# First feed-forward half of a macaron block: order of loads, splits and outputs changed

## The chip, the cores and the metric

The kernel runs on one core of one Trainium2 chip. The metric is the device time of one execution in microseconds. The five engines have these names in the profile: PE is TensorE (PEld its weight loads), DVE is VectorE, ACT is ScalarE, POOL is GpSimd, SP is SyncE, which here issues most DMAs.

## The reference

```python
x = L0_attn_x                                   # 32 x 256 x 128, f32
x = x + 0.5 * ffn(layernorm(x), ...)            # first half: this change
x = x + attn(layernorm(x), ...)                 # 16 heads, relu features, causal
x = x + 0.5 * ffn(layernorm(x), ...)

def ffn(x):                                     # 8 experts, all of them run
    h = layernorm(x) * gamma + beta
    probs = softmax(h @ Wr + br)                # over 8 experts
    # expert 0: W1, b1, W2, b2 as they are; experts 1..7: all the same
    # perturbed W1, b1, W2, b2: the 5% of smallest magnitude times 1.8,
    # the 5% of largest magnitude times 0.2
    y0 = gelu(x @ W1 + b1) @ W2 + b2            # 128 -> 512 -> 128
    y1 = gelu(x @ W1p + b1p) @ W2p + b2p
    return probs[0] * y0 + (sum of probs[1:]) * y1
```

## The kernel before, in words

All 8192 tokens lie in SBUF as `x_all`; NT = 16 tiles of T = 512 tokens (SUB = 4 groups of 128) run through each stage, and a hidden row of 512 is cut into FC = 4 chunks of 128. Every engine has its own program, written out by hand, and they meet on semaphores; nothing reorders them.

The first feed-forward half runs as two loops. The clean loop (`clean_body`, L1319 on TensorE) takes each tile through W1 in three products of reduced precision (`mm3`, L1292: high times high, high times low, low times high), gelu on ScalarE and W2 in one full-precision product per chunk (L1327), and in the same turns it looks for the thresholds of the perturbation, bit by bit: VectorE compares all magnitudes with a trial value (L859), TensorE counts (L1277), ScalarE copies the counts, TensorE sums them, VectorE decides (L867) and proposes (L912). It also normalises the next tile (L928) and transposes it (L1289). ScalarE copies the transposed tile twice (`xnT`, and its rounded high part `xnTh`, L501), VectorE subtracts for the low part `xnTl` (`low_part`, L994), and GpSimd keeps a copy of the tile (L764), the power for the normalisation (L675) and that for the logits (L684). Logits go to `z_all`, the clean results to `ytok_all`.

Between the loops VectorE perturbs W1 and W2 (L1223), GpSimd perturbs the biases in 14 small instructions (L801 to L807), and the logits of all tiles are scaled and shifted on VectorE (L998). Then the perturbed loop (`perturbed_body`, L1360 on TensorE, L506 on ScalarE, L1023 on VectorE) runs the tiles again with the perturbed weights: VectorE splits the kept tile anew (`split_again`, L1010), W1 in three products, W2 in one full-precision product per chunk (L1368), and VectorE adds both results to `x_all`, each with its probability (L1042 from SBUF, L1019 from PSUM). GpSimd raises 2 to the logits, tile by tile (L811), and VectorE makes the probabilities of one tile per turn (L954). The last two tiles also prepare the first two tiles of the attention (normalise, transpose, project to queries, keys and values). Then come 16 tiles of attention and 16 of the second feed-forward half, where W2 is already taken in three products for six of eight chunks (L1424 to L1426).

The loads stand in SyncE's and ScalarE's queues at the start of each program (L342 to L351, L416 to L427): weights first, the tokens of tile 0 as the sixth.

## Time and profile before

| | us |
|---|---|
| median of 3 runs | 912.49 (911.39 to 914.82) |
| the profiled execution | 913.23 |
| its span | 911.5 |
| TensorE busy | 875.0 (96%) |
| VectorE busy | 696.8 (76%) |
| ScalarE busy | 569.9 (63%) |
| GpSimd busy | 444.4 (49%) |

A row of the timeline gives the start in the span, the duration, the engine, the line of the kernel, the instruction and its tiles (written tile first), and in brackets how long the engine had been idle and what ended that. Matrix products overlap in the pipe, so a record of one is longer than the distance to the next; the chain gives the distances. One full-precision product of 512 columns has two records. The granted clock is TensorE's, as a share of full speed.

### The profile page before, as it was taken

The numbers are of one execution on the slowest core, as the hardware profiler recorded it, in microseconds if no ns is written. First come the engines' busy times: TensorE is split into PE (matmuls) and PEld (weight loads), VectorE is DVE, ScalarE is ACT, GpSimd is POOL, SyncE is SP. The second block draws the span as 40 slices with busy tenths as digits, with TensorE's granted clock in tenths as the row PEclk, the third lists the DMA queues.
The fourth block names the chain that finished last, engine by engine and source line by source line (L and its number), as shares of the span: only waits on it lengthen the run. The fifth ranks groups of instructions, "written<-read, shape, count | busy, mean of one in ns | idle before, by whom it ended". The sixth has DMA issues, their size and how long they took to land.

```text
span 911.5 us, 25681 instructions
## 1 busy us (share of the span) xinstructions
PE 875.0 (96%) x8466; PEld 628.1 (69%) x8466; DVE 696.8 (76%) x1998; ACT 569.9 (63%) x1071; POOL 444.4 (49%) x504
## 2 busy tenths in 40 slices
PE   1999999999998999999999999999999999999997
PEld 1565566566665777777777777877786777777775
DVE  6888888866667778778777878887778777777774
ACT  1465666555454766666666666666546787787775
POOL 8345343799951121322112222222017888888884
PEclk9999999999999999999999999999999999999999
DMA  8200000000003344343333444444410000000000
GB/s 202 47 0 12 0 0 0 1 0 0 0 0 93 95 117 115 99 108 98 99 99 101 115 115 98 109 115 115 107 35 24 24 23 12 23 23 12 23 23 24
DMA packets 46789, 52.56 MB, mean 58 GB/s; under 512 B 8032, under 2 KB 25952, under 8 KB 46752
## 3 DMA queue, kind: packets, MB, share of 16 engines
q1 hardware_dynamic: 44736, 51.60, 21.7%
q10 hardware_dynamic: 2016, 0.47, 0.3%
q8 instruction: 22, 0.36, 0.2%
q14 instruction: 15, 0.12, 0.0%
HBM read 5.58 MB, written 4.19 MB: 11 GB/s over the span
## 4 chain that ended last, share of the span: by engine, by line
PE 85%; DVE 6%; ACT 4%; issue 2%; POOL 2%; DMA 1%; SPq 1%; POOLq 0%; DVEq 0%; ACTq 0%
PE bank L1512 13%; PE bank L1294 7%; PE bank L1545 6%; PE bank L1296 6%; PE bank L1295 6%; PE bank L1327 6%; PE bank L1523 6%; PE bank L1368 6%; PE bank L1493 4%; PE bank L1428 3%; PE bank L1548 3%; PE bank L1289 3%; PE bank L1424 2%; PE bank L1426 2%; PE bank L1425 2%
## 5 line engine op out<-in xcount | busy, mean ns | idle before, releaser
L1117 DVE TENSOR_TENSOR aw<-bank,causal 128x512 f32<-128x512 f32 x256 | 159.1, 684 | 48.5 <-PE bank L1512 47.5
L1512 PEld LDWEIGHTS bank<-qf,kf 64*128 64x128 f32 x2048 | 123.6, 189 | 19.6 <-issue 6.7
L1512 PE MATMUL bank<-qf,kf 64*128 64x128 f32 x2048 | 135.8, 279 | 1.3 <-DVE kf L1167 1.0
L548 ACT COPY aw<-bank 128x512 f32<-128x512 f32 x128 | 68.8, 590 | 76.2 <-PE bank L1523 76.2
L722 POOL TENSOR_TENSOR anTl<-xnT,anTh 128x512 fp32r<-128x512 f32 x14 | 18.0, 1287 | 192.2 <-ACT anTh L570 192.2
L531 ACT ACTIVATE qf<-bank 128x512 f32<-128x512 f32 x128 | 69.4, 595 | 51.7 <-PE bank L1493 51.6
L703 POOL TENSOR_TENSOR ez<-two,z 128x32 f32<-128x32 f32 x16 | 94.0, 5874 | 8.1 <-DVE z L1080 8.1
L811 POOL TENSOR_TENSOR ez_all<-two,z_all 128x32 f32 x16 | 86.7, 5449 | 1.0 <-DVE z_all L1007 1.0
L1545 PE MATMUL bank<-aw,v_aug 128*32 128x256 f32 x1024 | 80.2, 385 | 0.0
L1327 PE MATMUL bank<-qf,w_clean 128*128 128x512 f32 x128 | 69.7, 629 | 0.0
L1523 PE MATMUL bank<-qf,kf 64*128 64x128 f32 x1024 | 68.1, 272 | 0.0
L442 ACT ACTIVATE qf<-bank,b_clean 128x512 f32<-128x512 f32 x64 | 44.1, 690 | 31.7 <-PE bank L1296 31.7
L1063 DVE TENSOR_TENSOR qk_stack<-qf,qk_stack 128x512 fp32r<-128x512 f32 x64 | 44.8, 701 | 24.7 <-ACT qk_stack L457 24.2
L1523 PEld LDWEIGHTS bank<-qf,kf 64*128 64x128 f32 x1024 | 62.7, 188 | 0.0
L736 POOL TENSOR_TENSOR ctxnT<-ctxv,rden 128x512 f32<-128x512 f32 x15 | 19.2, 1282 | 87.8 <-DVE rden L1134 87.8
L674 POOL TENSOR_TENSOR var_eps<-mean_var,eps_tile 128x4 f32<-128x4 f32 x48 | 9.7, 202 | 105.3 <-DVE mean_var L877 105.3
L457 ACT CAST qk_stack<-qf 128x512 fp32r<-128x512 f32 x96 | 59.3, 618 | 1.6
L1368 PE MATMUL bank<-qf,w_perturbed 128*128 128x512 f32 x128 | 60.1, 592 | 0.0
L1167 DVE TENSOR_SCALAR kf<-bank 128x512 f32<-128x512 f32 x64 | 43.4, 678 | 20.0 <-PE bank L1493 17.9
L1134 DVE RECIPROCAL rden<-den 128x128 f32<-128x128 f32 x64 | 57.7, 925 | 0.8 <-DMA ctxv<-ctxT 0.8
L478 ACT ACTIVATE qf<-bank,b_perturbed 128x512 f32<-128x512 f32 x64 | 44.0, 689 | 22.2 <-PE bank L1296 20.9
L478 ACT ACTIVATE qf<-bank,b_clean 128x512 f32<-128x512 f32 x64 | 44.0, 688 | 19.4 <-PE bank L1296 17.8
(227 smaller groups left out, 2223.2 us busy)
## 6 DMA issues: line engine op xcount, KB each, us to landing
qk_stack<-qk_high SPq DMA_DIRECT2D x128, 128.0 KB, 2.7
qk_stack<-qk_low SPq DMA_DIRECT2D x128, 128.0 KB, 2.7
den<-ctxT SPq DMA_DIRECT2D x32, 128.0 KB, 2.1
ctxv<-ctxT SPq DMA_DIRECT2D x32, 128.0 KB, 2.0
out_x<-x_all SPq DMA_DIRECT2D x16, 256.0 KB, 2.3
x_all<-in_L_attn_x SPq DMA_DIRECT2D x7, 512.0 KB, 7.1
w_clean<-in_L_ffn_W SPq DMA_DIRECT2D x2, 256.0 KB, 3.9
x_all<-in_L_attn_x SPq DMA_DIRECT2D x2, 256.0 KB, 5.9
```

Of the source, the lines that this page charges most:

```text
L478: nc.scalar.activation(hid[k][:, :], H_BANK[k % (3 if e else 2)][:, :], ACT.Gelu_apprx_tanh, bias=b1c[e][:, k:k + 1]).then_inc(hid_ready, 1)
L531: nc.scalar.activation(dst[2 * (g % 2) + y][:, :], src[y][:, :], ACT.Relu).then_inc(feat_ready, 1)
L548: nc.scalar.copy(aw[g % 2][:, :, e, :, P:S], CROSS_BANK[e][:, :].rearrange("p (b y t) -> p b y t", b=NSEQ, y=2)).then_inc(cross_ready, 1)
L703: nc.gpsimd.tensor_tensor(ez[:, :, :], two[:, :, :], z[:, :, :], ALU.pow).then_inc(ez_ready, 1)
L811: nc.gpsimd.tensor_tensor(ez_all[:, bass.ds(t * SUB, SUB), :], two[:, :, :], z_all[:, bass.ds(t * SUB, SUB), :], ALU.pow).then_inc(ez_read ...
L1117: V.tensor_tensor(blocks, DIAG_BANK[b][e][:, :].rearrange("p (y k t) -> p y k t", y=2, k=2), causal[:, :].unsqueeze(1).unsqueeze(1).to_bro ...
L1294: mm(dst, wh, high[:, :], start=True, stop=False)
L1327: mm(Y_BANK[0][:, :], w2[0][:, k, :], hid[k][:, :], start=(k == 0), stop=(k == FC - 1)).then_inc(hid_used, 1)
L1368: mm(PY_BANK[:, :], w2[1][:, k, :], hid[k][:, :], start=(k == 0), stop=(k == FC - 1)).then_inc(hid_used, 1)
L1512: last = mm(DIAG_BANK[b][e][:, at:at + P], k[rows, cols], q[rows, cols], start=True, stop=True)
L1523: last = mm(CROSS_BANK[e][:, at:at + P], k[rows, b * S:b * S + P], q[rows, b * S + P:(b + 1) * S], start=True, stop=True)
L1545: mm(C_BANK[rows, b * S:(b + 1) * S], keys, scored[:, 0:S], start=(y == 0 and b == 0), stop=False, tile_position=(0, j * VW), skip_group_c ...
```

## The change

- Loads: the tokens of tile 0 first, then W1, W2, tile 1, the attention's weights, tiles 2 and 3; the columns needed early go through ScalarE's queue, the late ones through SyncE's behind the tokens. GpSimd's constants come in the order of need; those of the attention move into the clean loop.
- Start: the ranking of the biases (`rank_biases`, ten reductions on VectorE) moves behind the start of the loop, into turns 3 to 7; the transposes of the attention's weights move into the first tile.
- Clean loop: ScalarE copies the high part first; the first product waits for it alone; the low part is subtracted by GpSimd (`clean_low`), ahead of its copy for later. The bias perturbation moves ahead of GpSimd's last two turns.
- Seam: two of the logits' operations go to GpSimd; one exponential on ScalarE takes the place of the 16 powers, and VectorE makes all probabilities at once. The first perturbed chunks start ahead of the last clean transposes.
- Perturbed loop: W2 in three products of reduced precision (`perturbed_output`). Hidden chunks 0 and 2 are rounded and subtracted by GpSimd (`first_split`), chunks 1 and 3 rounded by ScalarE (`first_high`) and subtracted by VectorE (`first_low`). The output of a chunk comes three hidden chunks later; hidden chunks have four PSUM banks, and the split tokens two buffers.
- The last three perturbed tiles carry the preparation of the attention (`to_last` 2, 1, 0) instead of the last two; the last two chunks of the last tile keep the full-precision product (`whole`).

```diff
+            sp.dma_start(x[:, 0:SUB, :], x_dram[:, 0:SUB, :]).then_inc(x0_loaded, 16)
             sp.dma_start(w1[0][:, :, :], W1.rearrange("h (c f) -> h c f", c=FC)).then_inc(w1_loaded, 16)
             sp.dma_start(w2[0][:, :, :], W2.rearrange("(c f) h -> f c h", c=FC)).then_inc(w2_loaded, 16)
+            sp.dma_start(x[:, SUB:2 * SUB, :], x_dram[:, SUB:2 * SUB, :]).then_inc(x1_loaded, 16)
             sp.dma_start(wqkv_sb[:, :, :], Wqkv.rearrange("(a o) c -> o a c", a=3)).then_inc(w_loaded, 16)
             sp.dma_start(wout_sb[:, :], Wout).then_inc(w_loaded, 16)
-            sp.dma_start(wr_sb[:, :], Wr).then_inc(w_loaded, 16)
-            sp.dma_start(x[:, 0:SUB, :], x_dram[:, 0:SUB, :]).then_inc(x0_loaded, 16)
-            sp.dma_start(x[:, SUB:2 * SUB, :], x_dram[:, SUB:2 * SUB, :]).then_inc(x1_loaded, 16)
-            sp.wait_ge(cols_loaded, 16 * N_COLS)
...
-            def perturbed_body(t, before_last=False, last=False):
-                for k in range(FC):
-                    gelu(1, FC * (t + NT), k)
-                    if before_last and k == 2:
-                        act.wait_ge(xnT_kept, NT)
-                        xnT_copy(NT)
-                if before_last:
-                    act.wait_ge(cols_loaded, 16 * N_COLS)
...
+            def first_high(t, k):
+                act.wait_ge(hid_ready, FC * (t + NT) + k + 1)
+                nc.scalar.copy(fh[k][:, :], hid[k][:, :]).then_inc(first_high_act, 1)
...
+                gelu(1, q, 2)
+                if not first:
+                    perturbed_y(t - 1, 1 - par)
+                gelu(1, q, 3)
+                if to_last != 0:
+                    first_high(t, 3)
+                if first:
+                    act.wait_ge(z_all_ready, 1)
+                    nc.scalar.activation(ez_all[:, :, :], z_all[:, :, :], ACT.Exp, scale=1.0 / LOG2E).then_inc(exp_ready, 1)
...
+            def clean_low(n):
+                pool.wait_ge(xnT_ready, n + 1)
+                pool.wait_ge(xnTh_step, n + 1)
+                nc.gpsimd.tensor_tensor(xnTl[:, :], xnT[:, :], xnTh[:, :].bitcast(F32),
+                                        ALU.subtract).then_inc(xnT_split, 1)
...
             def clean_body(t):
-                second_norm(t, t, rstd2_all[:, bass.ds(t * SUB, SUB)])
-                keep_xnT(t)
                 rstd_pow(t + 1)
-
-            with pool.Fori(0, 3) as i:
-                clean_body(i)
-            pool.wait_ge(cols_loaded, 16 * N_COLS)
+                second_norm(t + 1, t + 1, rstd2_all[:, bass.ds((t + 1) * SUB, SUB)])
+                clean_low(t + 1)
+                keep_xnT(t + 1)
...
+            second_norm(0, 0, rstd2_all[:, 0:SUB])
+            bit_values(range(3, BITS))
+            keep_xnT(0)
+            clean_body(0)
+            nc.gpsimd.memset(proj_copies[:, :].bitcast(F32), 0.0).then_inc(proj_zeroed, 1)
+            clean_body(1)
+            pool.wait_ge(w2_loaded, 16)
+            matrix_scaled(0, w1)
+            clean_body(2)
+            matrix_scaled(1, w2)
+            clean_body(3)
+            nc.gpsimd.memset(v_aug[0][:, :, :], 0.0).then_inc(late_step, 1)
+            clean_body(4)
+            nc.gpsimd.memset(v_aug[1][:, :, :], 0.0).then_inc(late_step, 1)
+            clean_body(5)
+            attention_constants()
+            clean_body(6)
...
+            with pool.Fori(10, NT - 3) as i:
                 clean_body(i)
...
-            pool.wait_ge(z_all_ready, 1)
-            def powers(t):
-                nc.gpsimd.tensor_tensor(ez_all[:, bass.ds(t * SUB, SUB), :], two[:, :, :],
-                                        z_all[:, bass.ds(t * SUB, SUB), :], ALU.pow).then_inc(ez_ready, 1)
-
-            with pool.Fori(0, 7) as i:
-                powers(i)
+            with pool.Fori(NT - 3, NT - 1) as i:
+                clean_body(i)
+
+            pool.wait_ge(z_raw_ready, NT)
+            pool.wait_ge(logit_b_copied, 1)
+            pool.wait_ge(rstd2_ready, NT)
+            step = Steps(pool, z_all_step, 0)
+            step(nc.gpsimd.tensor_tensor(z_all[:, :, :], z_all[:, :, :],
+                                         rstd2_all[:, :].unsqueeze(2).to_broadcast([P, G, E]), ALU.mult))
+            nc.gpsimd.tensor_tensor(z_all[:, :, :], z_all[:, :, :],
+                                    logit_b[:, :].unsqueeze(1).to_broadcast([P, G, E]), ALU.add).then_inc(z_normed, 1)
+
+            pool.wait_ge(first_w2h, 1)
+            nc.gpsimd.tensor_tensor(pw2l[:, :, :], w2[1][:, :, :], pw2h[:, :, :].bitcast(F32),
+                                    ALU.subtract).then_inc(first_w2_split, 1)
+
+            def first_split(t, k):
+                pool.wait_ge(hid_ready, FC * (t + NT) + k + 1)
+                nc.gpsimd.tensor_copy(fh[k][:, :], hid[k][:, :]).then_inc(first_high_pool, 1)
+                if k == 0:
+                    pool.wait_ge(first_high_pool, 2 * t + 1)
+                else:
+                    pool.wait_ge(first_high_pool, 2 * t + 2)
+                nc.gpsimd.tensor_tensor(fl[k][:, :], hid[k][:, :], fh[k][:, :].bitcast(F32),
+                                        ALU.subtract).then_inc(first_low_pool, 1)
+
+            def perturbed_body(t):
+                first_split(t, 0)
+                first_split(t, 2)
+
+            pool.wait_ge(proj_placed, 16 * COPIES // 2)
+            for t in range(4):
...
-                low_part(t + 1)
...
+            def first_low(t, k):
+                dve.wait_ge(hid_ready, FC * (t + NT) + k + 1)
+                if k == 1:
+                    dve.wait_ge(first_high_act, 2 * t + 1)
+                else:
+                    dve.wait_ge(first_high_act, 2 * t + 2)
+                V.tensor_tensor(fl[k][:, :], hid[k][:, :], fh[k][:, :].bitcast(F32), ALU.subtract).then_inc(first_low_dve, 1)
+
+            def perturbed_body(t, par, first=False, third=False, to_last=None):
+                if to_last == 2:
+                    normalise(NT, 0)
+                if to_last != 0:
+                    dve.wait_ge(hid_psum, FC * (t + NT))
+                    split_again(t + 1, 1 - par)
+                if to_last == 1:
                     qk_low(0, 0)
+                if to_last == 2:
                     stats(NT + 1, 1)
-                if last:
-                    values(0, 0, CROSS_BANK[1])
+                if not first:
+                    add_clean(t)
+                first_low(t, 1)
+                if to_last == 2:
+                    split_xnT(NT, anTh, anTl)
+                if to_last == 1:
+                    qk_low(0, 1)
+                    normalise(NT + 1, 1)
+                    stats(NT + 2, 2)
+                if to_last == 0:
                     split_xnT(NT + 1, anTh, anTl)
-                    stats(NT + 2, 2)
+                else:
+                    first_low(t, 3)
+                if first:
+                    all_probabilities()
+                    dve.wait_ge(ytok_kept, NT)
+                    add_clean(t)
+                else:
+                    add_perturbed(t - 1)
+                if third:
+                    stats(NT, 0)
+                if to_last == 1:
+                    values(0, 0, X_BANK)
...
+            for c in range(FC + 1):
+                rank_biases(range(c, c + 1))
+                clean_body(3 + c)
...
+            split_again(0, 0)
+            perturb_matrix(1, w2)
+            V.tensor_copy(pw2h[:, :, :], w2[1][:, :, :]).then_inc(first_w2h, 1)
...
-                pe.wait_ge(xnT_split, t + 1)
+                pe.wait_ge(xnTh_step, t + 1)
                 hidden(0)
+                if first:
...
                 pe.wait_ge(xnT_split_again, t + 1)
                 hidden(0)
-                hidden(1)
+                if first:
+                    hidden(1)
+                    pe.wait_ge(z_raw_ready, NT)
+                    pe.wait_ge(logit_b_copied, 1)
+                    clean_transposed(NT - 1, PTOK_BANK)
+                    pe.wait_ge(ytok_kept, NT - 1)
+                    hidden(2)
+                    hidden(3)
+                    pe.wait_ge(first_w2_split, 1)
+                else:
+                    perturbed_output(t - 1, 1 - par, 1)
+                    if to_last == 2:
+                        xn_transposed(NT)
+                    hidden(1)
+                    if to_last == 1:
+                        pe.wait_ge(qk_low_ready, 1)
+                        qk_projected(0, 1)
+                    perturbed_output(t - 1, 1 - par, 2)
+                    hidden(2)
+                    if to_last == 0:
+                        pe.wait_ge(v_ready, 1)
+                        xn_transposed(NT + 1)
+                    perturbed_output(t - 1, 1 - par, 3)
+                    hidden(3)
+                perturbed_output(t, par, 0)
...
+            def perturbed_output(t, par, k, whole=False):
+                dst, start, stop = PY_BANK[par], k == 0, k == FC - 1
+                if whole:
+                    pe.wait_ge(hid_ready, FC * (t + NT) + k + 1)
+                    last = mm(dst[:, :], w2[1][:, k, :], hid[k][:, :], start=start, stop=stop)
+                else:
+                    if k % 2 == 1:
+                        pe.wait_ge(first_high_act, 2 * t + k // 2 + 1)
+                        pe.wait_ge(first_low_dve, 2 * t + k // 2 + 1)
+                    else:
+                        pe.wait_ge(first_high_pool, 2 * t + k // 2 + 1)
+                        pe.wait_ge(first_low_pool, 2 * t + k // 2 + 1)
+                    mm(dst[:, :], pw2h[:, k, :], fh[k][:, :], start=start, stop=False)
+                    mm(dst[:, :], pw2h[:, k, :], fl[k][:, :], start=False, stop=False)
+                    last = mm(dst[:, :], pw2l[:, k, :], fh[k][:, :], start=False, stop=stop)
```

## Rows read from the trace of the kernel before

**Rows 1.** The page: busy time of each engine over the span.

```profile
PE 875.0 (96%) x8466; PEld 628.1 (69%) x8466; DVE 696.8 (76%) x1998; ACT 569.9 (63%) x1071; POOL 444.4 (49%) x504
```

**Rows 2.** Stretches: busy time of each engine, granted clock, DMA share, GB/s.

```profile
22.17:35.69 13.52, 12.60 (x75) 7.16 (x75) 10.69 (x47) 4.74 (x12) 3.44 (x7) 1.00 0.38 88
...
35.69:167.01 131.32, 129.90 (x1082) 78.38 (x1080) 113.02 (x478) 82.27 (x196) 56.86 (x107) 1.00 0.01 3
...
176.68:286.69 110.01, 109.55 (x403) 68.96 (x403) 70.91 (x271) 56.79 (x83) 87.06 (x20) 1.00 0.03 6
```

**Rows 3.** The chain that ended last, in a perturbed tile: start us, us, what.

```profile
200.51 2.58 PE bank L1368 x6
...
206.69 0.23 PE bank L1295
...
207.16 2.58 PE bank L1368 x6
```

**Rows 4.** Timeline of the start: start us, us, engine, line, instruction [idle before].

```profile
1.99 3.76 POOL L637 MEMSET v_aug<- 128x2176 f32 x2
...
4.67 1.87 DVE L847 TENSOR_SCALAR abs_w<-w_clean 128x512 int32<-128x512 int32 x2 [3.59 <-DMA w_clean<-in_L_ffn_W]
...
8.45 1.28 ACT L594 ACT_TABLE_LOAD   x1 [8.45 <-issue]
...
9.20 0.88 DVE L871 BATCH_NORM_STATS2 bn<-x_all 128x6 f32<-128x128 f32 x4 [2.66 <-DMA x_all<-in_L_attn_x]
...
22.17 0.77 PE L1294 MATMUL bank<-xnTh,w1h_clean 128*128 128x512 f32 x1
```

**Rows 5.** Groups by line on VectorE, first 27 us: times, busy us, mean ns.

```profile
L893 DVE TENSOR_SCALAR_CACHE_REDUCE compared<-abs_b_row,abs_b 128x512 f16<-128x512 f32 x8 | 5.5, 742 | 0.0
```

**Rows 6.** Timeline around the start of a clean tile.

```profile
110.06 0.59 ACT L501 CAST xnTh<-bank 128x512 fp32r<-128x512 f32 x1
...
110.33 0.61 POOL L764 COPY xnT_all<-xnT 128x512 f32 x1 [1.48 <-ACT xnT L431]
...
110.68 0.80 DVE L996 TENSOR_TENSOR xnTl<-xnT,xnTh 128x512 fp32r<-128x512 f32 x1 [1.01 <-ACT xnTh L501]
...
111.57 0.48 PE L1294 MATMUL bank<-xnTh,w1h_clean 128*128 128x512 f32 x1
...
113.96 0.20 POOL L674 TENSOR_TENSOR var_eps<-mean_var,eps_tile 128x4 f32<-128x4 f32 x1 [3.02 <-DVE mean_var L877]
...
117.17 0.22 DVE L867 TENSOR_SCALAR keep<-bank,bits_f 128x2 int32<-128x2 f32 x1 [0.23 <-PE bank L1284]
```

**Rows 7.** Timeline of the second feed-forward stage: GpSimd and VectorE side by side.

```profile
703.07 1.28 POOL L693 TENSOR_TENSOR qk_stack<-qf,qk_stack 128x512 fp32r<-128x512 f32 x1
...
703.55 1.35 DVE L1063 TENSOR_TENSOR qk_stack<-qf,qk_stack 128x512 fp32r<-128x512 f32 x1 [1.04 <-ACT qk_stack L457]
...
752.89 1.29 POOL L693 TENSOR_TENSOR qk_stack<-qf,qk_stack 128x512 fp32r<-128x512 f32 x1
...
752.97 1.12 DVE L950 SCALAR_TENSOR_TENSOR x_all<-bank,prob,x_all 128x128 f32 x4
```

**Rows 8.** Timeline of the seam between clean and perturbed tiles.

```profile
166.36 0.56 POOL L801 TENSOR_SCALAR b_tier<-n_more 128x4 f32<-128x4 f32 x1
...
171.78 2.74 PE L1327 MATMUL bank<-qf,w_clean 128*128 128x512 f32 x6
...
173.39 0.19 POOL L807 TENSOR_TENSOR b_perturbed<-b_clean,b_tier 128x1 f32<-128x1 f32 x1
...
176.68 0.47 PE L1294 MATMUL bank<-xnTh,w1h_perturbed 128*128 128x512 f32 x1 [0.72 <-issue]
```

**Rows 9.** Stretch after TensorE's idle time at the start of the attention stage.

```profile
290.06:295.07 5.01, 5.01 (x39) 3.89 (x41) 1.49 (x3) 1.57 (x3) 1.44 (x2) 0.66 0.62 153
```

**Rows 10.** Groups by line on VectorE, 180 to 274 us.

```profile
L940 DVE TENSOR_TENSOR xnTl<-xnT_all,xnTh 128x512 fp32r<-128x512 f32 x14 | 9.7, 693 | 0.5
...
L938 DVE CAST xnTh<-xnT_all 128x512 fp32r x11 | 4.7, 427 | 2.8 <-DVE prob L963 2.8
```

469 lines of the change are left out of this document (261 added, 208 removed).

## The prediction

> **What bounds the kernel now.** I read the page first, then the stages as stretches, then the timeline of one turn of each loop. The page says that TensorE is busy for 875.0 of 911.5 us [rows 1], so only an idle or cheaper TensorE shortens the kernel. The change touches the first 300 us. There the stretches [rows 2] show four parts: a start in which TensorE does almost nothing until 22.17; a first clean tile of 13.52 us; the 15 further turns up to the last tile's start (131.32 us), in which TensorE is busy for 129.9; and the perturbed stage, 176.68 to 286.69, 110.0 us, TensorE busy for 109.6. Fourteen turns are the 131.32: the tile after them starts at 167.01, and a quiet one takes 9.24, so about 1.9 us of it are stalls. A perturbed tile takes 6.65 us: the same three W2 products come back after 207.16 - 200.51 [rows 3].
>
> The profiled execution took 913.23 us, 911.5 of span and 1.7 around it; the median of the runs is 912.49. I sum in differences and put them on both.
>
> **Start (tokens first).** Now VectorE waits 3.59 us for W1 (from then 4.67) and gets the tokens at 9.20; the first hidden product starts at 22.17 [rows 4]. Behind the tokens lie the bias rankings: eight reductions of 0.74 us, with two short ones and their accumulator reads some 6 us [rows 5]. With the tokens first in SyncE's queue I put their landing where W1's is now, 4.7 to 5.2. Then: statistics 0.88 and aggregation, some 1.3, to 6.3; GpSimd's add and power, some 1.5, to 7.8; the normalisation behind a comparison on VectorE and behind GpSimd's 1.28 us subtraction for W1's low part, to 10.4; transposes and the first ScalarE copy, some 1.7; the second matrix's first comparison, which VectorE does in between and which the count queued on TensorE ahead of the first hidden product needs, to 12.8. Bounds 11.8 and 14. So the stage starts 9.4 us sooner. The first tile then holds the four transposes of the attention's weights and one small product, 1.5 us at the slow rate of that stretch (the first records are 0.77 long and later ones under 0.5 [rows 4, 6]), and loses a 0.9 us wait on VectorE. Sum: **-8.8** (-10 to -7). The column loads on ScalarE's queue and the row loads on SyncE's are needed later than the tokens and are hidden by the first tile.
>
> **Clean stage.** TensorE's work per turn stays; what changes is what it waits for. The low part of the tokens moves from VectorE to GpSimd. Now VectorE's 0.80 us ends at 111.48 and the tile starts at 111.57, so there is 0.1 us of margin [rows 6]. New: the high part is copied first and two of the three products need only it, so the third is due at 112.11; ScalarE's second copy would end at 110.65, so GpSimd can begin at 110.80 and takes 1.28 (its own row at that size [rows 7]), to 112.08. Level, if the port (below) is free; if VectorE's two comparisons are in the way, up to 0.35 late. I take 0.1 in each of 15 turns, 1.5 (0 to 5). The rankings, 1.4 us each, now lie in turns 3 to 7. VectorE gives back 0.80, but must wait for GpSimd's 1.28; its margin to the point where it meets TensorE again is 0.23 [rows 6]. I take 0.2 in each of five, 1.0 (0 to 6). GpSimd waits 3.02 us per turn for the statistics now, after its copy [rows 6]; with the subtraction ahead of the copy the copy ends 1.8 later, which leaves 1.2. Into these stretches go the scaled matrices, the zeroed value tiles (1.9 each [rows 4]), the masks: 1 to 2 us each, against a few such items now; 0.5 (0 to 2). The bias perturbation, 14 small instructions, lies today where nobody waits, from 166.36 to 173.58 [rows 8], and so costs nothing; it moves ahead of the tile before last, in front of GpSimd's power for the normalisation, on which VectorE, and then the transposes, wait. It takes 4.6 us without collisions (14 of 0.33), 7.2 as now, against 1.2 of room; VectorE hides some. I take 2.0 (0 to 5). Sum: **+5.0** (0 to 12).
>
> **Turn from clean to perturbed.** TensorE now starts its last three W2 products at 171.78 (2.6 us, to 174.4), then waits for y, its transposes and their copy until 176.68 [rows 8]. In the changed kernel two hidden chunks come first: 2.2 sooner. But the first output product now needs W2's high part (VectorE), its low part (GpSimd, 1.28) and GpSimd's copy and subtraction of the first hidden chunk (0.61 + 1.28 [rows 6, 7]), all in a row behind the perturbation of W2 and two of the logits' operations. I get 180.0 to 181.6; TensorE has work until 177.3. An idle TensorE has a price of its own: after 1.9 us without work before 290.06 the granted clock was 0.66 of full speed over the next 5.0 us [rows 9], that is, mostly the lower of its two levels, 1.2 GHz; 1.7 us were lost. Against a first tile that is done by 182.6 now: first output 180.8, four outputs 2.8, about 1.0 later, and 1.0 for the clock. The exponential replaces 16 powers and is one ScalarE instruction of 0.7 us with a table load on each side, 1.28 each [rows 4]; 3.3 us in ScalarE's queue, which stands idle while the others split, so I cost it at nothing; without that cover it delays the next tile's first gelu by up to 2. Sum: **+2.0** (-1 to +6). The page "ScalarE: Activation LUTs" of the Trainium skill (What ACT_TABLE_LOAD costs) puts a switch at about 2.66 us with a drain behind the load; by it the pair would be 5.3 and this term an estimated 1 to 2 us higher. The row here shows the next instruction right after the 1.28.
>
> **Perturbed tiles.** One full-precision W2 product costs 2.58/3 = 0.86 us [rows 3]; three reduced ones, at 0.23 each like those of the hidden chunks [rows 3], 0.69. Four per tile save 0.68: TensorE alone would need 5.97 instead of 6.65. What it needs now is hidden chunks split into high and low: GpSimd makes both of two chunks (2 x (0.61 + 1.28) = 3.8 us per tile), ScalarE and VectorE the other two. ScalarE has the time: 56.8 busy of 110 [rows 2] plus 32 casts, each about as long as its copy of that size, 0.59 [rows 6]. VectorE loses its small probability steps and gains 2 x 0.69.
>
> The point that decides is not any engine's sum. Rows of two pairs show it [rows 7]. At 703.07 GpSimd subtracts for 1.28; VectorE's subtraction of two SBUF tiles, given at 703.55, takes 1.35 instead of 0.69, that is, it ran from 0.14 us before GpSimd's end. At 752.89 the same GpSimd instruction leaves VectorE's four additions from PSUM at 1.12, undisturbed. So VectorE and GpSimd take turns when both read SBUF that way. Now GpSimd is in its powers in this stage, which disturb nothing (VectorE's subtraction means 693 ns beside them [rows 10]). New, per tile: GpSimd 3.8; VectorE's cast 0.43, three subtractions 2.07, four additions of the clean part, as long as those from PSUM, 1.1, 3.6 [rows 7, 10]. Together 7.4, less 0.14 at each of some six changes of hands, **6.6 us**, more than TensorE's 5.97. The lag of three chunks hides latency, not this. For 13 tiles between the special ones I take 6.55: **-1.3** (-8.8 at 5.97, +10 at 7.4).
>
> **Attention a tile sooner.** The same normalisations, projections and statistics, spread over three tiles and mostly on VectorE, which is the tight one: +1.0 (-2 to +4) for the last three tiles. The query and key moves (16 issues on SyncE) start about one tile sooner and no longer hold ScalarE at the start of attention: -0.7 (-2 to 0). The order at the seam (last transposes, addition, key features) stays, so its idle time stays.
>
> Sum: -8.8 + 5.0 + 2.0 - 1.3 + 1.0 - 0.7 = **-2.8**: 910.4 for an execution like the profiled one, **909.7** against the median.
>
> **Rivals.**
> A. TensorE sets the perturbed stage (5.97 per tile): the turns of the port fall into gaps. For it: VectorE has 1.1 us per tile from PSUM beside which GpSimd is free. Against: 6.6 of turns do not fit 5.97. The tiles give -8.8 instead of -1.3, and turn and end some 2 less: -12.3, 900.2.
> B. The clean stage keeps its 9.24 and the start is pure gain. For it: the third product is due just when the low part is ready. Against: 0.23 of margin. -7.8, 904.7.
> C. Slower: the two engines' instructions run one after the other with no gain at the changes and with VectorE's queue in between: 7.4 per tile instead of 6.65. Place: the low parts that the output products need; price 13 x 0.75 = 9.8 instead of -1.3, and 1 to 2 at the end: +9.5, 922. It decides from about 7.1 per tile on, where the rest of the gain is used up. The page "SBUF - State Buffer" of the Trainium skill (Who interferes with whom) says this of a VectorE instruction with two SBUF inputs beside a GpSimd one that reads SBUF: whichever is first has the port pair for its whole length and the other is blocked. The trace agrees but for the 0.14.
> D. The tokens do not land first or the first tile waits elsewhere: part of the range.
>
> **Chances.** Forecast (905 to 914.5) 0.40, A 0.25, B 0.15, C 0.20. About 0.5% (4.6 us) is what a measurement can tell from no change. Faster by more: A, most of B, an eighth of the forecast: 0.43. Slower by more: C and a little: 0.22. Within: 0.35. The range for 8 in 10 reaches into A and C: 899 to 920.
>
> **What would show it.** The first hidden product near 12.8; 15 clean turns with a mean of some 9.5; one turn near the end of the stage that is 2 us longer; an idle TensorE of 3 to 4 us in the first perturbed tile, with a lower clock after it; perturbed tiles of 6.5 and VectorE subtractions with a mean well over 0.69. If tiles take 6.0 and those means stay at 0.7, the argument of the port is wrong; if the first hidden product starts after 15, the start is.

## The result: slower by 1.3%

The changed kernel takes 924.5 us (median; 920.7 to 927.6) against 911.9 for the kernel before on the same chip: ratio 1.0133, 95% interval 1.0092 to 1.0174. The forecast was 909.7 with a range up to 920; the case that came true is nearest to rival C (slower, 922). The profiled execution took 922.8, its span 921.1. The four executions lie 6.9 us apart, with granted clocks of 0.983 to 0.994. The interval of each run below that stays above 919 us overlaps with the changed kernel's, so what such a run shows is read from the marks of one profile each, and not from its median.

The page of the profile says first that TensorE did no more work than before, but that it no longer sets the end alone. The busy line answers to [rows 1]. The second line is the chain of work that ended last, by engine; there TensorE had 85% before and VectorE 6%.

```profile
PE 873.5 (95%) x8528; PEld 638.8 (69%) x8528; DVE 747.8 (81%) x1938; ACT 594.5 (65%) x1110; POOL 449.0 (49%) x569
...
PE 73%; DVE 14%; ACT 5%; issue 4%; POOL 3%; DVEq 1%; DMA 0%; POOLq 0%; SPq 0%; ACTq 0%
```

The same stretches as in [rows 2], of the changed kernel: first tile, further clean turns up to the first perturbed chunk, perturbed stage up to the first features of attention.

```profile
12.06:24.65 12.59, 12.59 (x81) 7.69 (x82) 10.68 (x45) 6.07 (x18) 5.45 (x48) 1.00 0.98 249
...
24.65:175.42 150.77, 142.78 (x1114) 82.80 (x1113) 135.43 (x495) 87.20 (x205) 92.41 (x151) 0.98 0.01 3
...
175.42:299.50 124.08, 106.59 (x469) 81.89 (x470) 116.17 (x240) 82.81 (x124) 75.88 (x73) 0.97 0.07 17
```

VectorE is busy for 116 of the 124 us of the perturbed stage (70.9 of 110.0 before), though it issues fewer instructions (240 against 271). To divide the time I use five marks that can be read from TensorE's timeline in every kernel of this study: the logits' products of each clean tile, the first perturbed chunk, the transposes of y of perturbed tiles 1 and 11 (the first tile is 0), and the first features. The table below has these differences for all kernels:

| kernel | logits of clean tile 1 at | 14 clean turns | to first perturbed chunk | to y of tile 1 | mean of 10 tiles | from y of tile 11 to features |
|---|---|---|---|---|---|---|
| before | 37.29 | 131.29 | 8.10 | 14.33 | 6.65 | 29.15 |
| changed | 26.67 | 142.29 | 6.46 | 23.77 | 6.99 | 30.43 |
| gelu behind the exponential | 25.04 | 143.91 | 6.46 | 23.04 | 6.71 | 30.41 |
| biases late | 25.70 | 136.62 | 5.38 | 25.64 | 6.99 | 29.43 |
| clean low part on VectorE | 25.76 | 138.72 | 6.11 | 23.87 | 7.09 | 31.63 |
| value tiles early | 26.25 | 137.88 | 6.46 | 23.71 | 6.99 | 30.41 |
| whole W2 | 25.76 | 141.17 | 6.45 | 19.00 | 6.67 | 28.18 |
| no GpSimd in the loop | 25.59 | 141.09 | 6.46 | 18.61 | 6.32 | 28.02 |
| short GpSimd splits | 25.72 | 139.81 | 6.46 | 21.73 | 6.03 | 27.49 |
| three chunks | 24.88 | 141.12 | 6.46 | 19.40 | 6.54 | 28.80 |
| first chunk whole | 25.37 | 141.11 | 6.45 | 22.18 | 6.98 | 29.43 |
| combined, two chunks | 25.92 | 133.38 | 5.39 | 21.82 | 6.32 | 28.00 |
| combined, three chunks | 26.14 | 133.39 | 5.38 | 21.50 | 6.17 | 29.89 |
| and low part on VectorE | 25.44 | 132.80 | 5.38 | 19.79 | 6.32 | 28.01 |
| and logits' steps later | 25.85 | 132.78 | 5.38 | 19.77 | 6.32 | 28.00 |
| last, three chunks | 26.42 | 132.77 | 5.38 | 20.30 | 6.16 | 28.57 |

So the change gains 10.6 at the start, loses 11.0 in the clean turns, gains 1.6 up to the first perturbed chunk, and loses 14.1 in the perturbed stage (9.4, 3.4 and 1.3 by the last three columns; the lag of three chunks puts some of the first into the place of the last). Attention starts 12.8 late; the span ends 9.6 late, so 3.2 come back behind it. Of these, 1.6 lie behind the second group of features and are no gain of the change. TensorE is idle for 1.86 us ahead of that group in both kernels; behind it the granted clock was 0.66 before [rows 9] and 1.00 in the changed kernel, and with the biases late, where this code is the same, 0.66 again:

```profile
302.86:307.87 5.01, 5.01 (x60) 4.12 (x61) 2.95 (x5) 2.62 (x5) 0.00 (x0) 1.00 0.01 3
```

```profile
296.00:301.01 5.01, 5.01 (x40) 3.91 (x41) 1.56 (x3) 2.26 (x4) 0.00 (x0) 0.66 0.00 0
```

In the clean turns two groups of the stretch 24.6 to 167 stand out: the comparison's mean was 479 ns before, and GpSimd's new subtraction is the only large addition in every turn. They show that VectorE is held up, but most of that is hidden: eight of the fourteen turns are only 0.04 to 0.23 us over 9.24, 1.0 in all. The rest of the 11.0 lies in the six others, which hold GpSimd's constants (five turns, 6.0 over 9.24 where the kernel before has 1.9 of stalls) and its perturbation of the biases (one turn, 5.9).

```profile
L973 DVE TENSOR_SCALAR below<-abs_w,trial 128x512 f16<-128x512 f32 x110 | 63.3, 617 | 0.5
...
L834 POOL TENSOR_TENSOR xnTl<-xnT,xnTh 128x512 fp32r<-128x512 f32 x15 | 20.3, 1355 | 42.3 <-ACT xnT L467 42.3
```

The clearest single case is two integers per partition in the timeline of the first turn. This instruction takes 0.15 in the turn before; here it ends at 25.50, with GpSimd's subtraction (25.47):

```profile
22.59 0.15 DVE L1032 TENSOR_TENSOR found<-found,keep 128x2 int32<-128x2 int32 x1
...
23.86 1.61 POOL L834 TENSOR_TENSOR xnTl<-xnT,xnTh 128x512 fp32r<-128x512 f32 x1 [3.93 <-ACT xnT L467]
...
24.25 1.25 DVE L1032 TENSOR_TENSOR found<-found,keep 128x2 int32<-128x2 int32 x1
```

In the perturbed loop the same in the groups of 180 to 286 ([rows 10] has the subtraction at 693; the addition took 347):

```profile
L917 POOL TENSOR_TENSOR first_low<-qf,first_high 128x512 fp32r<-128x512 f32 x29 | 42.8, 1476 | 2.3
...
L1144 DVE SCALAR_TENSOR_TENSOR x_all<-ytok_all,prob_all,x_all (+1 forms) x60 | 33.3, 616 | 0.0
...
L1590 PE MATMUL bank<-first_high,pw2h 128*128 128x512 f32 x55 | 23.2, 421 | 11.4 <-DVE first_low L1155 6.1 <-POOL first_low L917 5.2
...
L1155 DVE TENSOR_TENSOR first_low<-qf,first_high 128x512 fp32r<-128x512 f32 x28 | 23.0, 840 | 5.3 <-ACT first_high L555 5.2
...
L514 ACT ACT_TABLE_LOAD x6 | 7.7, 1283 | 5.2 <-PE bank L1449 5.2
```

The last line is one that the forecast did not have (it had one gelu load): the gelu table is loaded six times, once in each turn of the loop over pairs of tiles.

### The profile page after: what moved, and what is told of

Same layout as the page of the kernel before. It is cut to its first block, busy times and chain, and to the rows that moved or that the text cites. A ratio compares the mean times of both kernels' runs of the same rounds, so it can differ in the third digit from the quotient of the medians.

```text
span 921.1 us, 25537 instructions
## 1 busy us (share of the span) xinstructions
PE 873.5 (95%) x8528; PEld 638.8 (69%) x8528; DVE 747.8 (81%) x1938; ACT 594.5 (65%) x1110; POOL 449.0 (49%) x569
## 4 chain that ended last, share of the span: by engine, by line
PE 73%; DVE 14%; ACT 5%; issue 4%; POOL 3%; DVEq 1%; DMA 0%; POOLq 0%; SPq 0%; ACTq 0%
PE bank L1708 13%; PE bank L1741 7%; PE bank L1719 6%; PE bank L1447 4%; PE bank L1689 4%; PE bank L1449 4%; PE bank L1448 4%; PE bank L1744 3%; DVE below L973 3%; PE bank L1624 3%; PE bank L1494 3%; PE bank L1442 2%; PE bank L1620 2%; PE bank L1622 2%; PE bank L1621 2%
## 5 line engine op out<-in xcount | busy, mean ns | idle before, releaser
L973 DVE TENSOR_SCALAR below<-abs_w,trial 128x512 f16<-128x512 f32 x124 | 69.4, 602 | 0.6
L514 ACT ACTIVATE qf<-bank,b_perturbed 128x512 f32<-128x512 f32 x64 | 43.2, 687 | 31.1 <-PE bank L1449 30.4
L478 ACT ACTIVATE qf<-bank,b_perturbed 128x512 f32<-128x512 f32 x64 | 44.0, 688 | 18.1 <-PE bank L1449 18.1
L744 POOL TENSOR_TENSOR rstd<-var_eps,minus_half 128x4 f32<-128x4 f32 x48 | 49.6, 1033 | 3.8
```

Of the source, the lines that this page charges most:

```text
L478: nc.scalar.activation(hid[k % 4][:, :], H_BANK[k % 3][:, :], ACT.Gelu_apprx_tanh, bias=b1c[e][:, c:c + 1]).then_inc(hid_ready, 1)
L514: nc.scalar.activation(hid[k][:, :], (PH_BANK[k] if e else H_BANK[k % 2])[:, :], ACT.Gelu_apprx_tanh, bias=b1c[e][:, k:k + 1]).then_inc(hi ...
L973: last = V.tensor_scalar(below[g][:, col, :], mag[g][:, :], trial[g][:, col:col + 1].bitcast(F32), None, ALU.is_lt)
```

## The experiments

My theory after the result: GpSimd's new instructions and VectorE's take turns (the port, as forecast), and that alone sets the perturbed tile. The rivals: the order with its lag of three chunks; VectorE's own load; ScalarE's table loads; and for the clean turns, the instructions that were put into GpSimd's queue.

**Short splits.** The decisive one. GpSimd rounds and subtracts 8 of the 512 columns from the second tile on, so this kernel leaves work out. Order, waits, products and table loads stay:

```diff
+                n = T if t == 0 else 8
-                nc.gpsimd.tensor_copy(fh[k][:, :], hid[k][:, :]).then_inc(first_high_pool, 1)
+                nc.gpsimd.tensor_copy(fh[k][:, 0:n], hid[k][:, 0:n]).then_inc(first_high_pool, 1)
...
-                nc.gpsimd.tensor_tensor(fl[k][:, :], hid[k][:, :], fh[k][:, :].bitcast(F32),
+                nc.gpsimd.tensor_tensor(fl[k][:, 0:n], hid[k][:, 0:n], fh[k][:, 0:n].bitcast(F32),
```

> GpSimd's casts and subtractions for hidden chunks 0 and 2 cover 8 columns instead of 512 from the second perturbed tile on (the rest of these high and low parts keeps the first tile's values, which leaves part of the work out). Nothing else changes: the order, the waits, TensorE's products and ScalarE's loads stay. Port theory: VectorE's additions of the clean part fall from a mean of 0.62 to about 0.28 us, its subtractions from 0.84 to 0.69, a perturbed tile takes 6.0 to 6.2 us instead of 6.92, 10 to 13 us off: 912. Rival (the order with its lag, or ScalarE's table loads, sets the 6.92): tiles stay above 6.7, at most 3 us off, 921 or more.

Measured: 906.8 us, ratio 0.9941 (0.9924 to 0.9959), 17 us under the changed kernel. Tiles take 6.03; TensorE's sum was 5.97. VectorE's instructions are the same, but the addition's mean is 346 ns and in the stretch 205 to 275 the subtraction's mean is 690. Groups of 180 to 270:

```profile
L1145 DVE SCALAR_TENSOR_TENSOR x_all<-ytok_all,prob_all,x_all (+1 forms) x60 | 17.0, 346 | 0.0
...
L918 POOL TENSOR_TENSOR first_low<-qf,first_high 128x8 fp32r<-128x8 f32 (+1 forms) x28 | 8.6, 307 | 2.3
```

The lag, the order, VectorE's load and the six table loads are all still there, so none of them makes a tile of 6.99 alone. The perturbed stage is 14.6 shorter (124.08 to 109.50): that is the price of GpSimd's long instructions there. (The rest of the 17 is not this edit's work: the turn with the biases, for one, took 12.56 instead of 15.11.)

The edit takes two things away at once: VectorE is no longer held, and GpSimd's own two instructions per chunk are shorter. Which of them counts is read from the ten tiles of the changed kernel (205.53 to 269.07). VectorE is busy in 61.18 of 63.54 us there, and in 40.34 of 54.27 with short splits. TensorE waits for VectorE's low part first, and little for GpSimd's own:

```profile
PE bank L1590 <- DVE first_low L1155: 5.4, 5, 1.7
PE bank L1590 <- POOL first_low L917: 1.8, 4, 0.5
```

(Each line gives the us waited, how often, and the longest.) With short splits there is no such wait. So most of the price is VectorE being held; no run separates the two fully.

**A gelu behind the exponential**, so that the loop begins with its table in place.

```diff
                     nc.scalar.activation(ez_all[:, :, :], z_all[:, :, :], ACT.Exp, scale=1.0 / LOG2E).then_inc(exp_ready, 1)
+                    nc.scalar.activation(gelu_warm[:, :], eps_tile[:, 0:1], ACT.Gelu_apprx_tanh)
```

> One gelu on a constant column is added on ScalarE right behind the exponential, so that the gelu table is back before the loop over pairs of perturbed tiles. In the changed kernel ScalarE loads that table again in each of six turns of the loop, 1.28 us each, in front of the first gelu of a pair. Port theory (VectorE and GpSimd hold each other up, and that sets the perturbed tile at 6.92 us): the six loads go from the trace, but the pair of tiles stays near 13.8 us and the kernel within 2 us of the changed one (about 923). Table theory (the loads hold up the hidden chunks): up to 6 x 1.28 = 7.7 us come off, a pair takes 12.6 us, 917. I expect the first, with 1 to 2 us off.

Measured: 919.5, ratio 1.0072 (1.0048 to 1.0095). The loads are gone from the loop and the ten tiles take 6.71 instead of 6.99, in turns 6.00 and 7.4 where it was 6.66 and 7.18; 3.5 us in the stage, more than I expected and half of the full 7.7. With short splits the same six loads cost next to nothing (6.03 against TensorE's 5.97), and so they do without GpSimd in the loop (6.32 against 6.31). My reading, not tested further, is that a load is hidden while ScalarE has room and costs once the two engines' turns have used that room up.

**Biases late**: the fourteen instructions go back behind the last clean turn.

```diff
-            with pool.Fori(10, NT - 3) as i:
+            with pool.Fori(10, NT - 1) as i:
                 clean_body(i)
             pool.wait_ge(bias_step, 4 + 2 * (FC + 1))
...
-            with pool.Fori(NT - 3, NT - 1) as i:
-                clean_body(i)
```

> Only the perturbation of the biases (14 small GpSimd instructions) moves back, from ahead of the last two normalisation powers to behind the last one. In the changed kernel the turn that begins at 144.6 takes 15.15 us where its neighbours take 9.44. If these instructions stand in the way of the power on which VectorE and then the transposes wait, that turn falls to 9.4 and the kernel loses 5 to 6 us: about 918.5. Rival (the long turn is a slow clock after some other stall, or the time comes back at the turn to the perturbed stage, where GpSimd now does them ahead of the logits): 1 us or less off, 923.

Measured: 919.1, ratio 1.0088 (1.0055 to 1.0122). The turn falls from 15.11 to 9.44. Not all of this is the instructions' own price: in seven other kernels whose last clean turns have the same code it took 15.13 once, 13.9 to 14.0 five times and 12.56 once, so the gain is 3.1 to 5.7, mostly 4.5. The timeline of the changed kernel shows the long one: GpSimd works through the list from 144.21, the normalisation's power comes behind it, VectorE waits 3.36 for the power, TensorE 2.28 and 0.46 for VectorE, and then runs at a granted clock of 0.50 for the next 5 us.

```profile
144.21 0.25 POOL L886 TENSOR_SCALAR b_tier<-n_more 128x4 f32<-128x4 f32 x1
...
149.14 1.04 POOL L744 TENSOR_TENSOR rstd<-var_eps,minus_half 128x4 f32<-128x4 f32 x1
150.22 0.35 DVE L1041 TENSOR_SCALAR xn<-x_all,mean_var,rstd 128x128 f32 x1 [3.36 <-POOL rstd L744]
...
151.80 0.38 PE L1430 MATMUL bank<-ones,below 128*128 128x1 f16 x8 [2.28 <-DVE below L973]
...
152.64 1.11 PE L1442 MATMUL bank<-ident,xn 128*128 128x128 f32 x4 [0.46 <-DVE xn L1041]
```

1.9 of the gain come back as a loss up to y of tile 1: the logits' two operations on GpSimd now stand behind the list.

**Value tiles early**: their two zeroings move into the start, where GpSimd waits for W1.

```diff
             bit_values(range(3))
+            nc.gpsimd.memset(v_aug[0][:, :, :], 0.0).then_inc(late_step, 1)
+            nc.gpsimd.memset(v_aug[1][:, :, :], 0.0).then_inc(late_step, 1)
...
             clean_body(3)
-            nc.gpsimd.memset(v_aug[0][:, :, :], 0.0).then_inc(late_step, 1)
             clean_body(4)
-            nc.gpsimd.memset(v_aug[1][:, :, :], 0.0).then_inc(late_step, 1)
```

> Only the two zeroings of the value tiles (GpSimd, 1.9 us each, writes only) move from turns 4 and 5 of the clean stage into the start, where GpSimd waits 3.4 us for W1. In the changed kernel turns 4 to 6 take 10.90, 10.89 and 10.21 us. In the same places two comparisons of VectorE take 2.94 and one 2.55 us instead of 0.88 and 0.44. If the zeroing holds up comparisons (they read one tile and write a half-precision one), turns 4 and 5 fall to 10.1 to 10.3, as the third (10.21) that has a ranking and no zeroing: 1.0 to 1.6 us off. If the ranking alone made them long, nothing changes: turns stay at 10.9 and the time within 0.5 us.

Measured: 920.6, ratio 1.0091 (1.0075 to 1.0108). Turns 4 and 5 fall from 10.90 and 10.89 to 9.28 and 9.30, further than I expected: the rankings that are still in them cost nearly nothing, the zeroings all of it. A zeroing reads nothing, yet VectorE's two comparisons beside it took 2.94 us, not 0.88. The changed kernel:

```profile
53.65 2.94 DVE L973 TENSOR_SCALAR below<-abs_w,trial 128x512 f16<-128x512 f32 x2
...
54.00 1.92 POOL L858 MEMSET v_aug<- 128x2176 f32 x1
...
56.64 0.35 PE L1430 MATMUL bank<-ones,below 128*128 128x1 f16 x8 [1.52 <-DVE below L973]
```

and the same place with the zeroing moved:

```profile
53.23 1.09 DVE L973 TENSOR_SCALAR below<-abs_w,trial 128x512 f16<-128x512 f32 x2
```

**Clean low part on VectorE.**

```diff
             def clean_body(t):
...
-                clean_low(t + 1)
                 keep_xnT(t + 1)
...
                 test(2 * t + 2, 1)
+                dve.wait_ge(xnT_ready, t + 2)
+                dve.wait_ge(xnTh_step, t + 2)
+                V.tensor_tensor(xnTl[:, :], xnT[:, :], xnTh[:, :].bitcast(F32), ALU.subtract).then_inc(xnT_split, 1)
```

> Only the subtraction for the tokens' low part in the clean turns goes back from GpSimd to VectorE (15 of them). Port theory: the comparisons' mean falls from 0.617 to about 0.48 us, quiet turns from 9.44 to 9.25 or so, the ranking turns lose part of their 1.7 us; 2 to 5 us off, about 920. Rival (VectorE's own queue is what sets the turns, so 15 x 0.7 us more on it costs): turns of 9.5 and more, ranking turns 0.8 longer, 925 to 928.

Measured: 921.8, ratio 1.0096 (1.0072 to 1.012); the clean turns 3.6 shorter. But 3.4 of this lie in the one turn with the biases (11.74 instead of 15.11); the thirteen others together gain 0.2. Both theories have a share. The comparison's mean falls to 512 ns and quiet turns are at 9.24 again; the five turns with two rankings take 10.0 to 10.3, since now VectorE's queue is full there.

```profile
L972 DVE TENSOR_SCALAR below<-abs_w,trial 128x512 f16<-128x512 f32 x112 | 52.7, 512 | 0.5
```

**Whole W2**: all four output products in full precision, the splits on all three engines taken out with it (not shown), the order kept.

```diff
-                if whole:
+                if True:
```

> All four W2 products of a perturbed tile in full precision as before the change; the splits of the hidden chunks on all three engines are gone, the lag and the order stay. TensorE then needs 6.65 us per tile. Port theory: nothing of GpSimd reads any more, tiles at 6.65 instead of 6.92, the first two tiles and the third from last lose their waits (about 5 and 2.5 us): 11 us off, 912 to 914. Rival (the lag of three chunks and VectorE's order cost by themselves): tiles of 6.9 or more, first tiles as now, 920 or more.

Measured: 913.4, ratio 1.0012 (1.0002 to 1.0023). Tiles of 6.67. The lag costs nothing in the loop; but with equal tiles the stage is still 3.8 longer than before (113.85 to 110.01), 4.7 up to y of tile 1, less 1.0 at the end.

**No GpSimd in the loop**: chunks 0 and 2 whole, 1 and 3 in three passes. GpSimd's splits are taken out (not shown).

```diff
-                if whole:
+                if whole or k % 2 == 0:
```

> Chunks 1 and 3 stay in three passes (ScalarE and VectorE split them), chunks 0 and 2 are multiplied in full precision, and GpSimd has nothing left in the loop. TensorE needs 4 x 0.17 / 2 = 0.34 less than 6.65: 6.31 us per tile. Port theory: tiles of 6.3 to 6.4, so that fewer reduced products make the stage shorter than more of them did: 907 to 910. Rival (VectorE's and ScalarE's own work sets 6.92): tiles of 6.7 and more, 918.

Measured: 907.3, ratio 0.9953 (0.9938 to 0.9968). Tiles of 6.32 against TensorE's 6.31. Half the reduction gives more than all of it: this kernel is 17 us under the changed one.

**Three chunks** in three passes (1, 2 and 3; ScalarE rounds, VectorE subtracts; GpSimd's splits are taken out and the waits renumbered, not shown).

```diff
-                if whole:
+                if whole or k == 0:
...
                 gelu(1, q, 2)
+                if to_last != 0:
+                    first_high(t, 2)
                 if not first:
                     perturbed_y(t - 1, 1 - par)
```

> Chunks 1, 2 and 3 in three passes, all split by ScalarE (high) and VectorE (low), chunk 0 in full precision, GpSimd free. TensorE needs 6.14 us per tile, VectorE 5.4 and ScalarE 5.3 plus half a table load of 1.28. Port theory: tiles of 6.15 to 6.3, the best of these four: 904 to 908. Rival (VectorE is too full, whatever GpSimd does): tiles of 6.6 and more, 912 to 918.

Measured: 910.5, ratio 0.9986 (0.9969 to 1.0003). Tiles of 6.54: a miss, and neither theory gave it. VectorE waits for ScalarE here (13.4 us in 18 waits between 205 and 275), and TensorE waits about 0.3 for y at the transposes, since the new copy stands ahead of it in ScalarE's queue.

**First chunk whole**: chunk 0 of perturbed tile 0 only, and the wait ahead of it asks for the perturbed W2 itself.

```diff
-                    pe.wait_ge(first_w2_split, 1)
+                    pe.wait_ge(weights_ready, 2)
...
-                if whole:
+                if whole or (isinstance(t, int) and t == 0 and k == 0):
```

> The changed kernel with one edit: chunk 0 of the first perturbed tile in full precision (GpSimd's cast and subtraction for it fall away), so that the first W2 product waits neither for W2's low part nor for GpSimd's two instructions. In the changed kernel TensorE stands idle for 3.42 us before that product, and the clock is at half for 3.7 us behind it. If that idle time is a loss of its own: features start 3 to 5 us sooner, 919. If VectorE's blocked queue behind it (a 1.63 us subtraction for the next tile, 2.77 us for two low parts) would have made TensorE wait anyway: 0 to 1.5 us, 922.

Measured: 919.7, ratio 1.0089 (1.0068 to 1.011). Up to y of tile 1 it gains 1.6: between the two expectations. So the 3.42 us of idle time are a loss of their own, but only about half of them come back; what takes the rest is, as I read it, what stands behind in VectorE's queue. The seam of the changed kernel, in its timeline:

```profile
171.60 1.58 DVE L1387 TENSOR_TENSOR w1l_perturbed<-w_perturbed,w1h_perturbed 128x512 fp32r<-128x512 f32 x1
...
172.71 1.60 POOL L903 TENSOR_TENSOR z_all<-z_all,logit_b 128x512 f32<-128x512 f32 x1
...
182.33 0.65 PE L1590 MATMUL bank<-first_high,pw2h 128*128 128x512 f32 x1 [3.42 <-POOL first_low L917]
...
187.35 4.03 DVE L1144 SCALAR_TENSOR_TENSOR x_all<-ytok_all,prob_all,x_all 128x128 f32<-128x128 f32 x4
...
192.58 0.50 PE L1447 MATMUL bank<-xpTh,w1h_perturbed 128*128 128x512 f32 x1 [1.77 <-DVE xpTl L1053]
```

**Combined, with two and with three chunks**: value tiles early, biases late, gelu behind the exponential, the first product waiting for W2 itself only; the second with y ahead of the copy on ScalarE. The lines show this last step against the kernel with three chunks; the other parts are as above.

```diff
                 gelu(1, q, 2)
-                if to_last != 0:
-                    first_high(t, 2)
                 if not first:
                     perturbed_y(t - 1, 1 - par)
+                if to_last != 0:
+                    first_high(t, 2)
```

> The edits that helped, together: value tiles zeroed in the start, biases perturbed behind the last clean turn, the gelu table back before the loop, chunks 0 and 2 of a perturbed tile in full precision with GpSimd out of the loop, and the first W2 product waiting for W2 itself, no longer for its low part. If the effects add (905 us with GpSimd out, less 3.2 for the value tiles, 4.5 for the long turn, 1 at the seam): 896 to 899. If they overlap (a shorter clean stage meets another wait at the seam, as with the biases moved alone, where the first perturbed tile grew by 2 us): 900 to 903.

> As the one before, but with chunks 1, 2 and 3 in three passes (ScalarE and VectorE), and the bias of y ahead of the copy of chunk 2's high part on ScalarE. With chunk 2's copy ahead of y the tile took 6.57 us, and TensorE waited 0.3 for y at its transposes in most tiles. If that order was the cause of the 6.57: tiles of 6.15 to 6.3, 895 to 898. If ScalarE's and VectorE's load is the cause: 6.5 again, 900.

Measured: 903.0, ratio 0.9897 (0.9878 to 0.9915), and 903.1, ratio 0.99 (0.9875 to 0.9926). The parts overlap: up to y of tile 1 the first takes 21.82, where the kernel without GpSimd in its loop takes 18.61. The tile with three chunks falls from 6.54 to 6.17, against TensorE's 6.14. I had put this down to the order on ScalarE, but the six table loads are gone from this loop too, and no run has one edit without the other, so the order is not shown as the cause. The time is level with two chunks all the same: in the profiled execution the tiles gain 1.6 us and the last three lose 1.9, of which some 1.5 are one slow clock (below).

**And the clean low part on VectorE**, with one ranking per turn in the wait ahead of it.

```diff
                 test(2 * t + 2, 1)
+                if chunk is not None:
+                    rank_biases(chunk, way)
                 dve.wait_ge(xnT_ready, t + 2)
```

> As the first of these, and also the clean low part back on VectorE, with the ten rankings one at a time in ten turns, in the wait of about 1 us that VectorE has there ahead of that subtraction. If the port sets the quiet turns at 9.28 to 9.45 and the rankings now lie in a wait: all turns but those with a GpSimd copy of the projection at 9.24, 1.5 to 2.5 us less than the first of these. If VectorE's queue is full: ranking turns of 9.8, 3 to 5 us more.

Measured: 900.6, ratio 0.9875 (0.9857 to 0.9894). Ten of the fourteen turns take 9.24 to 9.33; the others 9.49, 9.93, 10.15 and, with the constants of the projection, 10.70. The clean turns gain only 0.6, the seam another 2.0.

**The logits' steps later**, behind the second tile's split, and the same **with three chunks**.

```diff
-            logits_shifted()
             dve.wait_ge(bv_ready, SUB)
...
                     split_again(t + 1, 1 - par)
+                if first:
+                    logits_shifted()
```

> The kernel with the clean low part on VectorE too (900.6 us), with one step moved: VectorE's two steps on all logits (maximum and subtraction), which wait for GpSimd's two, come behind the second perturbed tile's high and low parts instead of ahead of them. If VectorE's queue order makes the 2.8 us of idle TensorE: the idle time falls under 0.5 us, the clock stays up, 2.5 to 4 us off, 897 to 898. If the length of the chain does (the exponential then comes later on ScalarE and holds the second tile's gelus): the wait only changes its name and the kernel stays within 1 us.

> As the one before, with chunks 1, 2 and 3 in three passes instead of 1 and 3. By the tiles (6.17 against 6.32) 12 x 0.15 = 1.9 us off; by the tile in which attention is first prepared (10.30 against 8.50 where both have been seen) 1.8 us more. If both hold, it is level with the one before, within 1 us; if the special tile's extra time came from the old order at the seam, 2 us faster.

Measured: 901.1, ratio 0.9877 (0.9851 to 0.9902), and 898.6, ratio 0.9859 (0.9827 to 0.9891). The wait of 2.79 for VectorE's low part becomes one of 2.06 for the next low part, and the stage keeps its length (111.01 after 111.03). This fits a chain through the list of biases, the logits and the exponential that is too long there, whatever the order; a shorter chain was not tried, so that stays a reading. The last kernel is the fastest of the study: 1.4% under the kernel before, where the change as it was made is 1.3% above it. Its lead of 2.5 us over the one ahead of it is not clearly the third chunk's: in the profiles (898.5 and 900.2) the stretch from the second to the third group of features, the same code in both, took 5.71 and 7.28.

## Why the prediction was wrong, step by step

- **Start** (-8.8, first hidden product at 12.8): right in kind, the gain forecast too small. It came at 12.06; at the second tile's logits the gain is 10.6.
- **Clean stage** (+5.0, measured +11.0): the first mis-sized step, and with 6.0 the largest. The low part's lateness (1.5) was about right: the quiet turns' excess over 9.24 sums to 1.0. The rankings (1.0) cost nearly nothing. The constants, taken at 0.5 (0 to 2), were 4.1. Turns 4, 5, 6, 8 and 9 are 1.66, 1.65, 0.97, 0.76 and 1.00 over 9.24, 6.0 together, against 1.9 of stalls before; I had asked only whether GpSimd had room for them, not whether they hold VectorE's comparisons. The bias perturbation, taken at 2.0 (0 to 5), was 5.9, or 4.7 in the kernels where that turn took 13.9. The 4.6 us for the list was right (144.21 to 148.78); that VectorE hides some was not, as VectorE stood idle for 3.36 us, and a slow clock came on top.
- **Turn to perturbed** (+2.0, up to 6; measured +7.8): the other large miss. The two hidden chunks did start sooner (1.6). The idle TensorE of 3 to 4 us with a lower clock behind it came as forecast (3.42, then 0.54 for 3.7 us). The first output product came at 182.33, not 180.0 to 181.6 (the last clean tile's logits stand 0.4 later than before). From the first perturbed chunk to y of tile 1 it took 9.4 longer than before; 4.7 of this are there with whole W2 and no splits too. I summed to the first output product only, and not the second tile's split and its low parts, which stand in VectorE's queue behind blocked instructions (187.35: four additions, 1.13 undisturbed, took 4.03). Where exactly the 4.7 that stay with whole W2 arise is open.
- **Table loads** ("I cost it at nothing"): two loads were expected, seven came (one for the exponential, six in the loop): the loop of pairs is entered with the exponential's table and loads gelu's in every turn. 3.5 us by the experiment. The load itself is 1.28, and the next gelu starts right behind it in the changed kernel too (185.21 and 186.50).
- **Perturbed tiles** (6.55; -1.3): the mechanism, turns between VectorE and GpSimd, was right. The turns had come to 6.6, and 6.55 was taken without a reason given. Without the table loads the tile took 6.71, with them 6.99. That 6.71 is so near 6.6 is in part luck: it is the mean of tiles of about 6.00 and 7.4 by turns, where the sum has every tile alike; why they alternate is open. The term is +3.4 (by ten tiles) instead of -1.3, of which the loads are 2.8.
- **Last three tiles** (+1.0): +1.3 from y of tile 11 to the features, where the lag of the transposes would by itself have made it shorter: 27.49 with short splits. VectorE's normalisation took 1.86 instead of 1.1 beside GpSimd's subtraction, TensorE waited 2.96 for it, and the clock fell (0.60), which in the kernel with the biases late it did not (29.43).
- **Attention start** (-0.7, -2 to 0): -3.2 behind the first features. Of this 1.6 is the clock behind an equal stall, as shown with the result; the other 1.6 is within the range, and not taken apart.
- **Rivals.** C had the right sign and cause, but the wrong place: it put 9.8 on the tiles, which gave 3.4 and did not reach its 7.1. That its 922 is near 924.5 is luck. A is what short splits shows once the port is free (6.03). B's clean turns of 9.24 are reached only with the low part back on VectorE and the comparisons undisturbed.

The Trainium skill, page "SBUF — State Buffer" (Who interferes with whom), says that a VectorE instruction with two SBUF inputs and a GpSimd one that reads SBUF exclude each other for the whole instruction. The two small integers above bear this out: 0.15 became 1.25. The comparisons have one SBUF input and were still held, 0.88 for two becoming 2.94. The page's rule for that names copies, casts and scalar operations in the two-port mode, and the comparison is a scalar operation. I had counted VectorE's new casts among the turns and let comparisons delay GpSimd's subtraction, but not the reverse. One row does not fit the rule for two inputs: beside GpSimd's powers of 5.4 us, which read two SBUF tiles, VectorE's subtraction of two SBUF tiles kept its 693 ns [rows 10]. There the measurement decides, so in this case the rule does not hold for every GpSimd instruction.

## What to carry to other kernels

Before work moves to GpSimd, list for each stretch what VectorE does beside it, and add the two engines' times for all forms that your own trace shows to exclude each other, zeroings included; room in GpSimd's queue says nothing about it. A cut in the bound engine's work that needs both VectorE and GpSimd may be worth more at half its size (two chunks split without GpSimd: 17 us less than four with it). And follow each moved step to the second instruction that waits behind it, and each one-off table switch into the loop that follows it.

## What the runs showed of the hardware that was not expected

- A GpSimd zeroing (1.92 us, nothing read) held VectorE's comparisons of one full-precision tile into a half-precision one. The same page of the Trainium skill (same section) says that a VectorE instruction in a two-port mode contends with GpSimd; the 2.94 us agree. The powers of 5.4 us each are the other surprise: both their inputs lie in SBUF, and they held up nothing. So that GpSimd reads SBUF does not alone decide what it costs VectorE.
- The clock after a stall is not the same every time. Two kernels (combined with three chunks, and the last one) have the same idle 1.94 us ahead of the same transposes; the granted clock of the 3.0 us behind it was 0.59 in the first and 1.00 in the second, and that tile took 10.30 and 8.76 (columns as in the stretches above):

```profile
252.00:255.00 3.00, 3.00 (x10) 2.46 (x11) 2.92 (x15) 1.00 (x2) 0.64 (x2) 0.59 0.02 5
```

```profile
250.42:253.42 3.00, 3.00 (x15) 2.56 (x16) 2.92 (x15) 1.58 (x3) 0.64 (x2) 1.00 0.00 0
```

- Likewise behind 2.96 us of idle time: 0.60 in the changed kernel at 274.00, 1.00 with the biases late. One clean turn with a stall of 1.52 took 10.90 and, in the kernel with the gelu behind the exponential, 12.50. So each such stall costs its length and, now and then, 1.2 to 1.6 us more. This also bounds what single profiles tell: a difference of 1.5 us at a stalled turn need be no effect of an edit.
